# A recurrent attention block with a gated FFN on one core: the output norm's power in one GpSimd call, and a new order of the steps

**Profiler page.** One profiled execution on the slowest core, in us unless ns is written; L12 is line 12 of the kernel. 1 busy time (PEld: TensorE's weight loads), 2 busy tenths in 40 slices (PEclk: granted clock), 3 DMA queues, 4 the chain that ended last, 5 costly groups with the idle time before them and its releaser, 6 DMA issues. The chain is left out here.

```text
span 842.9 us, 23726 instructions
## 1 busy us (share of the span) xinstructions
PE 775.4 (92%) x8656; PEld 440.3 (52%) x8656; DVE 672.9 (80%) x1173; ACT 663.7 (79%) x1094; POOL 528.9 (63%) x393
## 2 busy tenths in 40 slices
PE   1879999999999999999999999999999999999886
PEld 1334545656464555656455465645556464554543
DVE  4967778878888787888878888887888888787664
ACT  6768698797878879787887979787897978789352
POOL 2657558577565857666584766758486675848231
PEclk9999999999999999999999999999999999999999
DMA  9201012030110303011020302102030200202010
GB/s 325 91 2 34 19 33 71 1 102 0 43 57 11 89 0 100 0 53 46 14 86 0 100 0 62 38 16 84 0 100 0 74 26 17 82 2 73 2 52 26
DMA packets 41116, 40.62 MB, mean 48 GB/s; under 512 B 6400, under 2 KB 39936, under 8 KB 40576
## 3 DMA queue, kind: packets, MB, share of 16 engines
q1 hardware_dynamic: 40512, 36.05, 14.2%
q10 hardware_dynamic: 576, 4.19, 1.2%
HBM read 23.45 MB, written 8.39 MB: 38 GB/s over the span
## 5 line engine op out<-in xcount | busy, mean ns | idle before, releaser
L729 POOL TENSOR_TENSOR hl<-hf,hh 128x512 f16<-128x512 f32 x128 | 153.9, 1207 | 92.2 <-ACT hf L430 90.9
L447 ACT ACTIVATE Rx<-RK 32x256 f32<-32x256 f32 x384 | 160.5, 418 | 13.8 <-PE back_ps L1346 4.7
L740 POOL TENSOR_TENSOR yy<-yt,xnT 128x1024 f32<-128x1024 f32 x80 | 160.6, 2008 | 3.3 <-PE ffn_ps L1346 1.7
L952 DVE SCALAR_TENSOR_TENSOR yt<-front_ps,xb_s,delta 128x512 f32<-128x512 f32 x160 | 112.7, 746 | 30.5 <-PE front_ps L1346 28.2
L430 ACT ACTIVATE hh<-hid_ps,b_s,alpha 128x512 f16<-128x512 f32 x128 | 99.3, 776 | 31.1 <-PE hid_ps L1346 24.3
L770 POOL TENSOR_TENSOR rs<-ss,minus_half 128x8 f32<-128x8 f32 x32 | 68.6, 2157 | 79.7 <-DVE ss L1059 79.7
L1015 DVE COPY_PREDICATED PT<-masks_s,back_ps 128x512 f32<-128x512 uint8 x96 | 87.3, 909 | 33.1 <-PE back_ps L1346 31.0
L1346 PE MATMUL hid_ps<-xh,sign 128*128 128x512 f16 x256 | 98.1, 383 | 12.4 <-POOL xl L763 7.8
L1346 PE MATMUL ffn_ps<-hh,sign 128*128 128x512 f16 x256 | 97.6, 381 | 1.3 <-POOL hl L729 1.3
L430 ACT ACTIVATE hf<-hid_ps,b_s,alpha 128x512 f32<-128x512 f32 x128 | 98.8, 772 | 0.0
L1346 PE MATMUL hid_ps<-xl,sign 128*128 128x512 f16 x256 | 98.0, 383 | 0.0
(11 more groups left out here) (121 smaller groups left out, 1546.3 us busy)
## 6 DMA issues: line engine op xcount, KB each, us to landing
xt<-in_x SPq DMA_DIRECT2D x16, 512.0 KB, 4.2
xres<-in_x SPq DMA_DIRECT2D x16, 512.0 KB, 3.9
out_y<-xres SPq DMA_DIRECT2D x16, 512.0 KB, 3.3
xps<-xph SPq DMA_DIRECT2D x128, 32.0 KB, 1.9
xps<-xpl SPq DMA_DIRECT2D x128, 32.0 KB, 1.9
Rx<-in_w_cols ACTq DMA_DIRECT2D x1, 1024.0 KB, 7.1
w_stage<-in_w_rows ACTq DMA_DIRECT2D x1, 1024.0 KB, 9.8
yy<-in_w_cols ACTq DMA_DIRECT2D x1, 1024.0 KB, 12.0
```

Source lines behind the costliest of these rows:

```text
L447: last = act.activation(dst, src, ACT.Copy)
L729: pool.tensor_tensor(hl[:, m % 2, :], hf[:, m % 2, :], hh[:, m % 2, :], ALU.subtract)\
L740: pool.tensor_tensor(yy[:, o % 2, :].rearrange("p (a t) -> p a t", a=HB), yt[:, o % 2, :].rearrange("p (a t) -> p a t", a=HB), xnT[:, :, 1 ...
L952: last = dve.scalar_tensor_tensor(yt[:, o % 2, a * T:(a + 1) * T], front_ps[:, a * T:(a + 1) * T], xb_s[:, a, k:k + 1], delta[:, a, :], AL ...
```

**Old kernel.**

- median of 3 runs: 844.66 us
- profiled execution, its own time: 844.66 us
- span of its profile: 842.9 us
- TensorE matmul busy: 775.4 us (92%)
- VectorE busy: 672.9 us (80%)
- ScalarE busy: 663.7 us (79%)
- GpSimd busy: 528.9 us (63%)
- granted TensorE clock, mean: 0.998

**Reference program.**

```python
x = hidden_states                      # 16 sequences of 512 tokens, 256 channels
xn = _layernorm(x)
# s: five token-shift mixes of xn, projections r, w, k, v, g, then per head (4 heads, DK 32, DV 64):
#    o_t = r_t @ (S + u * k_t v_t);  S = exp(w_t) * S + k_t v_t
mean = o.mean(-1, keepdims=True)
var = o.var(-1, keepdims=True)
o = (o - mean) * jax.lax.rsqrt(var + EPS)          # the output norm, per token and head
o = o.reshape(..., VD) * gn_weight + gn_bias
s = (o * silu(g)) @ W_o.T
gate = silu(ffn(xn))                   # 256 -> 1024 -> 256, weights binarised to alpha * sign, gelu
return x + s * gate
```

**Change tried.** One `o_power` step for both halves takes the place of two; it waits for both sums and makes one 128x16 call. Both `o_normalise` steps wait for its one semaphore. The order of the steps in the lists of all engines is another: in the loop bodies the second half is normalised, gated and transposed first, both output transposes stand ahead of the last FFN block, the squares of both halves stand together, and so do the sums. The loop bodies of VectorE, ScalarE and GpSimd are also cut at another place of the row. The fill and the end lists are rearranged throughout. The core of it:

```diff
-        rs_ready = [sem(f"rs_ready{b}") for b in range(2)]
+        rs_ready = sem("rs_ready")
...
-            def o_power(n, p, _, b):
-                half = slice(b * HG, (b + 1) * HG)
-                pool.wait_ge(ss_eps_ready[b], n)
-                wait(pool, on_ready[b], p)
-                pool.tensor_tensor(rs[:, half], ss[:, half], minus_half[:, half], ALU.pow)\
-                    .then_inc(rs_ready[b], 1)
+            def o_power(n, p, _):
+                for b in range(2):
+                    pool.wait_ge(ss_eps_ready[b], n)
+                    wait(pool, on_ready[b], p)
+                pool.tensor_tensor(rs[:, :], ss[:, :], minus_half[:, :], ALU.pow).then_inc(rs_ready, 1)
...
             def o_normalise(n, p, _, b):
-                dve.wait_ge(rs_ready[b], n)
+                dve.wait_ge(rs_ready, n)
...
 # VectorE, body
+                do(z_silu, K)
                 do(decays, F, range(1, 4))
                 do(bonus_in, F)
-                do(z_silu, K)
                 do(o_variance, K, 0)
+                do(o_variance, K, 1)
                 do(take, F)
-                do(o_variance, K, 1)
+                do(o_normalise, K, 1)
+                do(o_normalise, K, 0)
                 do(shift, A)
-                do(o_normalise, K, 0)
-                do(o_normalise, K, 1)
+                do(o_gate, K, 1)
                 do(o_gate, K, 0)
-                do(o_gate, K, 1)
...
 # ScalarE, body
                 do(o_square, K, 0)
+                do(o_square, K, 1)
                 do(v_out, F)
-                do(o_square, K, 1)
...
 # TensorE, body
                 do(mus, F, 3)
-                do(ffn2, F, 4)
+                do(ffn1, F, 6)
                 do(level, K, 5)
                 do(k_proj, F)
                 do(k_transpose, K)
-                do(ffn1, F, 6)
+                do(ffn2, F, 4)
...
                 do(x_transpose, A)
                 do(ffn2, F, 6)
                 do(g_proj, F)
+                do(o_transpose, K, 1)
                 do(o_transpose, K, 0)
                 do(ffn2, F, 7)
-                do(o_transpose, K, 1)
                 do(ffn1, A, 0)
...
                 do(ffn1, A, 2)
+                do(diagonal, F)
                 do(mus, A, 0)
-                do(diagonal, F)
```

More of the change, by code:

```diff
@@ L370, in first @@
             def first():
-                do(load_residual, ROW0)
                 do(load_x, ROW1)
                 do(stack, ROW0)
+                do(load_x, ROW2)
                 do(stack, ROW1)
-                do(load_x, ROW2)
+                do(load_residual, ROW0)
+                do(stack, ROW2)
                 do(store, ROW0)
-                do(stack, ROW2)
             def body(A, F, K):
+                do(load_residual, K)
                 do(load_x, A)
-                do(load_residual, K)
                 do(stack, A)
@@ L569, in first @@
                 do(gelu, ROW0, 0)
+                do(gelu, ROW0, 1)
                 do(xpw_tanhs, ROW0)
                 do(xp_tanhs, ROW0)
-                do(gelu, ROW0, 1)
                 do(gelu, ROW0, 2)
                 do(gelu, ROW0, 3)
+                do(w_tanh, ROW0)
                 do(gelu, ROW0, 4)
-                do(w_tanh, ROW0)
-                do(gelu, ROW0, 5)
                 do(decay, ROW0)
                 do(r_out, ROW0)
+                do(gelu, ROW0, 5)
                 do(gelu, ROW0, 6)
                 do(k_out, ROW0)
+                do(ln_apply, ROW1)
                 do(gelu, ROW0, 7)
-                do(ln_apply, ROW1)
                 do(expand, ROW0, 0)
+                do(x_high, ROW1)
+                do(x_out, ROW1)
                 do(v_out, ROW0)
-                do(x_out, ROW1)
-                do(x_high, ROW1)
                 do(expand, ROW0, 1)
@@ L590, in first @@
                 do(y0_high, ROW1)
+                do(gelu, ROW1, 0)
                 do(z_out, ROW0)
-                do(gelu, ROW1, 0)
                 do(xpw_tanhs, ROW1)
                 do(xp_tanhs, ROW1)
+                do(expand, ROW0, 2)
                 do(gelu, ROW1, 1)
+                do(expand, ROW0, 3)
+                do(gelu, ROW1, 2)
                 do(z_tanh, ROW0)
-                do(expand, ROW0, 2)
-                do(gelu, ROW1, 2)
-                do(expand, ROW0, 3)
+                do(expand, ROW0, 4)
                 do(w_tanh, ROW1)
                 do(gelu, ROW1, 3)
-                do(expand, ROW0, 4)
                 do(gelu, ROW1, 4)
@@ L609, in first @@
                 do(kt_out, ROW0)
-                do(ln_apply, ROW2)
                 do(gelu, ROW1, 6)
                 do(gelu, ROW1, 7)
+                do(ln_apply, ROW2)
+                do(x_out, ROW2)
+                do(x_high, ROW2)
                 do(o_square, ROW0, 0)
+                do(o_square, ROW0, 1)
                 do(v_out, ROW1)
[L615 to L618, removed]
                 do(g_tanh, ROW1)
+                do(o_affine, ROW0, 1)
                 do(o_affine, ROW0, 0)
-                do(o_affine, ROW0, 1)
-                do(expand, ROW1, 1)
                 do(y0_high, ROW2)
                 do(gelu, ROW2, 0)
+                do(expand, ROW1, 0)
                 do(z_out, ROW1)
+                do(gelu, ROW2, 1)
                 do(xpw_tanhs, ROW2)
-                do(gelu, ROW2, 1)
                 do(xp_tanhs, ROW2)
-                do(z_tanh, ROW1)
+                do(expand, ROW1, 1)
                 do(gelu, ROW2, 2)
@@ L639, in first @@
                 do(expand, ROW1, 5)
+                do(gelu, ROW2, 5)
             def body(A, F, K):
-                do(gelu, F, 5)
                 do(k_out, F)
@@ L645, in body @@
                 do(gelu, F, 6)
+                do(z_tanh, K)
                 do(gelu, F, 7)
@@ L653, in body @@
                 do(expand, F, 0)
+                do(o_affine, K, 1)
+                do(o_affine, K, 0)
                 do(g_tanh, F)
-                do(o_affine, K, 0)
-                do(o_affine, K, 1)
                 do(z_out, F)
@@ L674, in body @@
                 do(expand, F, 5)
+                do(gelu, A, 5)
             def last():
-                do(gelu, ROWZ, 5)
                 do(k_out, ROWZ)
@@ L680, in last @@
                 do(o_square, ROWY, 0)
+                do(o_square, ROWY, 1)
                 do(v_out, ROWZ)
-                do(o_square, ROWY, 1)
+                do(z_tanh, ROWY)
                 do(o_affine, ROWY, 0)
                 do(o_affine, ROWY, 1)
+                do(g_tanh, ROWZ)
                 do(expand, ROWZ, 0)
+                do(gelu, ROWZ, 6)
                 do(expand, ROWZ, 1)
-                do(gelu, ROWZ, 6)
                 do(expand, ROWZ, 2)
+                do(gelu, ROWZ, 7)
                 do(expand, ROWZ, 3)
                 do(expand, ROWZ, 4)
-                do(g_tanh, ROWZ)
                 do(expand, ROWZ, 5)
+                do(z_out, ROWZ)
                 do(kt_out, ROWZ)
-                do(gelu, ROWZ, 7)
+                do(z_tanh, ROWZ)
                 do(o_square, ROWZ, 0)
                 do(o_square, ROWZ, 1)
-                do(z_out, ROWZ)
-                do(z_tanh, ROWZ)
                 do(o_affine, ROWZ, 0)
@@ L783, in first @@
                 do(mix_sum, ROW0, 0)
+                do(mix_sum, ROW0, 1)
                 do(h_low, ROW0, 3)
+                do(clear_rx, ROW0)
                 do(h_low, ROW0, 4)
-                do(mix_sum, ROW0, 1)
                 do(mix_sum, ROW0, 2)
-                do(clear_rx, ROW0)
+                do(ln_power, ROW1)
                 do(h_low, ROW0, 5)
-                do(ln_power, ROW1)
                 do(h_low, ROW0, 6)
                 do(mix_sum, ROW0, 3)
+                do(mix_sum, ROW0, 4)
                 do(h_low, ROW0, 7)
-                do(mix_sum, ROW0, 4)
                 do(x_low, ROW1)
                 do(diagonal_in, ROW0)
+                do(k_step, ROW0, 0)
                 do(h_low, ROW1, 0)
-                do(k_step, ROW0, 0)
                 do(h_low, ROW1, 1)
+                do(k_step, ROW0, 1)
                 do(mix_sum, ROW1, 0)
-                do(k_step, ROW0, 1)
-                do(mix_sum, ROW1, 1)
                 do(k_step, ROW0, 2)
                 do(h_low, ROW1, 2)
+                do(mix_sum, ROW1, 1)
                 do(h_low, ROW1, 3)
+                do(h_low, ROW1, 4)
                 do(k_step, ROW0, 3)
+                do(ln_power, ROW2)
                 do(mix_sum, ROW1, 2)
-                do(ln_power, ROW2)
                 do(k_step, ROW0, 4)
-                do(h_low, ROW1, 4)
+                do(h_low, ROW1, 5)
                 do(k_step, ROW0, 5)
-                do(h_low, ROW1, 5)
                 do(mix_sum, ROW1, 3)
@@ L815, in first @@
                 do(h_low, ROW1, 6)
+                do(x_low, ROW2)
+                do(o_power, ROW0)
                 do(h_low, ROW1, 7)
-                do(o_power, ROW0, 0)
-                do(o_power, ROW0, 1)
-                do(x_low, ROW2)
```

(236 more changed lines are left out.)

8 lines of the change are left out of this document (1 added, 7 removed).

**Forecast.** The prediction took TensorE to bound the steady rows. From 844.7 us it added 12 for the rows and 1 for the end part's lost overlap, and took off 3 for the new fill and end lists: 855 us, range 838 to 865.

**After the run.** Run time went up by 1.8%.

The changed kernel takes 860.17 us (median of 4 runs, 857.93 to 861.42) against 844.52 us before: ratio 1.0177, 95% interval 1.0162 to 1.0191, so 15.65 us slower. Its profiled execution took 859.47 us with a span of 857.4 us; the spans of the two profiled executions differ by 14.5 us.

What follows compares the result with a forecast made beforehand.

Steps and rivals of the forecast that it cites:

- 12 us on the rows: Steady loop rows: a net loss of 0.8 to 0.9 us a row over 14 rows, about 12 us.
- 2 us of gain on fill and end together: Fill and end: the lost overlap costs 1 us more in the end part, the new lists may win 3 us.
- TensorE bounds the rows, so a new wait costs its length: Steady rows of 48.9 us: TensorE is busy 290.14 of 300 us, so a new wait costs nearly its full length.
- The call would start near 448.9 in the row of before: Loop row: the merged power call waits for the second half, starting near 448.9 where the first power started at 447.84.
- the 452.2 us for the transposes: Loop row: TensorE gets to the output transposes at 452.2, before the normalisation, near 453.7, so they wait.
- Sixteen columns would take 3.5 to 4.3 us, 4.0 likely: GpSimd's merged power call: cost goes by columns, so sixteen take 3.5 to 4.3 us, 4.0 likely.
- The merged call would lose 1.3 us a row, and the new order win 0.3 to 0.5: Loop row: TensorE reaches the next row's FFN 1.3 us later; the new order may remove 0.3 to 0.5 us of gaps.
- the gap that was named: Loop row, TensorE: a gap of 0.55 us ahead of a level, an example of what the new order may remove.
- The net: Loop row: loss from the merged call less gain from the new order, +0.8 to +0.9 us a row.
- In the end part the lost overlap would cost 1 us, and the new fill and end lists win 3 us: End part without filler: 1 us lost; fill and end: 3 us won of 43 us of TensorE idle time.
- The other side, 839 us, needed a cheap call: Strongest case for faster: sixteen columns near 2.5 us, transposes don't wait, 839 us; faster in all had 0.40.

**Why the prediction was right, and which of its terms were not.**

The prediction was 855 us (838 to 865), slower with 0.52; the measured time is 860.17 us against 844.52. The direction and the main mechanism were right, and two terms were mis-sized. That the sum came as near as 5 us is partly luck. It put 12 us on the rows (counted as 14) and 2 us of gain on fill and end together. Between the spans of the two profiled executions (14.5 us) lie 8.0 us in the twelve loop rows, 1.0 us ahead of them and 5.5 us behind: one term was about 4 us too high, the other about 8 us too low.

The main cause is the lost overlap of the merged power call. The changed kernel with its one call split in two again, every list kept, took 841.7 us against 860.17: the merge alone costs 18.5 us in these lists, and the new lists by themselves win 3.4 us (845.13 us for the kernel before, run beside it). The merge saves nothing of note: in the loop one call of sixteen columns takes 3.17 us, two of eight take 3.25. But it starts about 1 us later, when the second half's sum is there. VectorE then idles 2.80 us ahead of the normalisation and not 1.80, the output transposes wait 0.41 us, and a row takes 49.56 us and not 48.57.

- **TensorE bounds the rows, so a new wait costs its length.** Mostly right. The row grew by 1.0 us with the merge, but only 0.8 of it is in the stretch of the transposes (attention to the next row's FFN 9.77 us, with two calls 8.98). The other 0.2 us comes through VectorE's queue: the low part of y0 comes later, and the mixing matmuls wait for it (5.84 us after that FFN block's start, with two calls 5.63). The changed kernel also has a 0.31 us wait of the diagonal's matmuls for the residual. It was not a cost of its own: with those matmuls put back behind the first mixing matmuls the kernel took 859.44 us.
- **The call would start near 448.9 in the row of before.** Right. It starts 3.88 us after the attention's matmuls, which is 448.86 there. (Between attention and the transposes lies one FFN block and not two; the 452.2 us for the transposes was right.)
- **Sixteen columns would take 3.5 to 4.3 us, 4.0 likely.** Wrong: 3.17 us. This step took the pair's 4.49 us as the call's own cost. A call of eight takes 1.64 us by itself; VectorE's SBUF-to-SBUF work stretched the pair: in the kernel before, with nothing but the token shift moved behind the normalisations, the pair took 3.58 us. The new lists move the shift away too.
- **The merged call would lose 1.3 us a row, and the new order win 0.3 to 0.5.** It lost 1.0 and the new order won 0.33 (48.57 us against 48.90, both with two calls). The size of the second was right by luck: the gap that was named, 0.55 us ahead of a level, is still there (0.56 us). What won is the order of the halves: with two calls and the first half first again in the loop the row took 48.90 us. The net was put at 0.8 to 0.9 us, where its own terms give 0.8 to 1.0, and is 0.66 us; over 12 loop rows that is 8 of the 14.5 us between the spans. The too long call was partly set off by the delay through VectorE that the sum left out.
- **In the end part the lost overlap would cost 1 us, and the new fill and end lists win 3 us.** This is the step that failed. From the last loop row's states' matmuls (28 small matmuls just ahead of the attention) to the end the changed kernel takes 5.5 us more than before, 111.3 against 105.8. Of these, 3.2 us lie behind the last row's states' matmuls; with two calls that stretch takes 19.55 us, as before. Two things make them up. The normalisation comes 2.4 us later (8.05 us after those matmuls started, before 5.69), and TensorE idles 4.07 us ahead of the transposes; with the old end lists and the merged call the transposes start just as late, 8.80 us after those matmuls (before 6.44), and the stretch is 1.8 us longer than before, where the sum had 1. The other 1.4 us are the clock. After the idle 4.07 us the granted clock is 0.66 on average in the 5 us from 843.0, part at 1.2 and part at 2.4 GHz, and four transposes take 0.97 us and not 0.66. With only the diagonal moved, and so the same end lists and the same idle 4.07 us, it was 0.50 there, which is 1.2 GHz throughout. With the old end lists TensorE idled 3.21 us there, the clock stayed at 1.00, and from the transposes to the end took 12.6 us and not 14.0. The new lists took an FFN block away from just there, but that the block holds the clock is not shown: with the merge alone in the old lists it stood there too, TensorE idled 3.20 us, and the clock was 0.66 in the 5 us from 868. The new lists won nothing in the end: with two calls the whole end part takes 106.8 us against 105.8. The last two rows' states' matmuls lie 39.4 us apart there, 39.73 with the old end lists and the merged call, and 37.94 before; what makes that difference stays open.
- **The other side, 839 us, needed a cheap call.** The condition was not met: the call took 3.17 us, where 2.5 was named. What would have brought 841.7 us was to leave the calls apart.

How much the merge costs depends on the lists. With the merged call in the old lists the kernel took 883.8 us, as the second half's square and sum stand behind other work and the shift holds up the call (3.89 us). The new lists, with squares and sums side by side and the shift behind the normalisation, win 24 us of that back, and only 3.4 us with two calls.

What stays open: the fill. The first loop row's states' matmuls start 0.96 us later than before in the changed kernel's trace, but with only the end lists put back, where the fill is the same, 0.09 us later, and with only the diagonal moved, where it is also the same, 1.95 us later; so scatter between executions hides what the new fill does. That TensorE no longer waits for GpSimd's low half of x is only argued from the traces. Which step makes the 1.5 us between the last two rows' states' matmuls was not tried.

**What to carry to other kernels.**

Merging two small calls saves only the fixed part of one, here 0.38 us by the estimate below, and it can pay only where both are ready at nearly the same time. Before counting a saved call, ask how much later the one call must start than the first of the two did, and which in-order queues stand behind its result. Take an operation's cost from a place where the neighbouring engine is quiet. In an end part with little filler, a wait can cost TensorE's clock as well, here 1.4 us.

**What the runs showed of the hardware.**

The time of GpSimd's power call goes by columns with a small fixed part: 4 columns 1.02 us, 8 columns 1.64, 16 columns 2.90, each near the shortest in the traces. A line through them, an estimate, has about 0.38 us fixed and 0.157 us a column. A call of eight in the end part of the kernel before:

```profile
791.29 1.64 POOL L770 TENSOR_TENSOR rs<-ss,minus_half 128x8 f32<-128x8 f32 x1 [0.26 <-DVE ss L1059]
```

VectorE's operations with two SBUF inputs and GpSimd's can hold each other up, either one the other. With the merge alone in the old lists, the 128x1024 shift started at 415.40, 0.11 us ahead of the power call, kept its 1.23 us, and the call took 3.89 us and not 2.90. With the shift moved behind the normalisations in the kernel before, GpSimd's 128x1024 subtraction started first, and the shift took 2.47 us. The Trainium skill, "SBUF — State Buffer", section "Who interferes with whom", says that a VectorE instruction with two SBUF inputs contends with a GpSimd instruction that reads SBUF, and that the order of issue decides who blocks; these two rows agree, with 0.99 us lost by GpSimd in the one and 1.24 us by VectorE in the other.
